# Causal mask of the attention probabilities: matmuls into the scores instead of selects after the exponential

## What was changed

All four exp parts get their causal mask on TensorE. After a bank's score matmuls, one more matmul (identity times a bf16 triangle of -1e30, broadcast over the heads of the bank) adds the mask to the diagonal blocks in PSUM, so the exponential gives 0 there. GpSimd's 64 selects are gone, and attend waits for the exponentials alone. A second mask tile is built at the start. The number of mask matmuls is 7 for a group of four heads, 112 in all; their shapes (64 of 128 columns, 32 of 256, 16 of 272) are those of the mask matmuls of the max steps. All five orders of steps are new; the number of warm transposes inside PE_ORDER goes from 65 to 22. In the diff of PE_ORDER only the lines with warm steps are shown, and of POOL_ORDER a piece.

```diff
 NEG_DMAS = NC * 16
 EXP_PARTS = [(0, 0, 2), (0, 2, 2), (1, 0, 4), (2, 0, 4)]
+MASKED_ON_PE = [0, 1, 2, 3]
+MASKED_ON_POOL = [part for part in range(len(EXP_PARTS)) if part not in MASKED_ON_PE]
 WARM_UP = 33
...
 PE_ORDER = [
-    (("first",), (0, 1)), (("tok", 1, 1), (2,)), (("tok", 1, 0), (3,)), (("warm", 0, 11), (4,)), (("tok", 2, 0), (0,)),
...
-    (("xnT", 2, 0), (1,)), (("warm", 0, 16), (0,)), (("max", 0, 2, 0, 2), (6, 7)), (("xnT", 2, 1), (0,)),
-    (("warm", 1, 2), (5,)), (("max", 0, 1, 0, 4), (4, 5)), (("max", 0, 2, 4, 2), (2, 3)), (("max", 0, 0, 0, 8), (6, 7)),
...
-    (("max", 1, 1, 0, 4), (0, 1)), (("max", 1, 2, 4, 2), (6, 7)), (("exp", 0, 1, 0), (4, 5)), (("warm", 2, 2), (2,)),
...
-    (("max", 1, 2, 8, 2), (0, 1)), (("attend", 0, 2), (4,)), (("qk", 3, 0), (0,)), (("warm", 1, 6), (6,)),
...
-    (("attend", 2, 0), (5,)), (("warm", 2, 7), (6,)), (("max", 3, 1, 0, 4), (2, 3)), (("max", 3, 1, 4, 4), (0, 1)),
...
-    (("hT", 5, 1), (3,)), (("hT", 5, 0), (4,)), (("warm", 3, 4), (5,)), (("warm", 3, 6), (6,)), (("xT", 8), (2,)),
...
-    (("xT", 10), (3,)), (("warm", 4, 5), (6,)), (("hT", 6, 0), (4,)), (("hT", 6, 1), (5,)), (("gu", 9, 0), (0,)),
...
-    (("hT", 8, 0), (0,)), (("dn", 7), (1,)), (("warm", 5, 3), (6,)), (("hT", 9, 0), (4,)), (("warm", 6, 3), (6,)),
...
+    (("first",), (0, 1)), (("tok", 1, 0), (2,)), (("tok", 1, 1), (3,)), (("warm", 0, 6), (4,)), (("tok", 2, 1), (0,)),
...
+    (("warm", 1, 2), (6,)), (("wturn", 0), (3,)), (("v", 1, 1), (4,)), (("qk", 1, 1), (5,)), (("bias",), (0,)),
...
+    (("qk", 2, 2), (0,)), (("wturn", 3), (1,)), (("neg", 0, 0), (4,)), (("warm", 2, 3), (5,)),
...
+    (("max", 1, 0, 0, 8), (4, 5)), (("max", 1, 1, 4, 4), (6, 7)), (("warm", 3, 2), (3,)),
...
+    (("gu", 8, 0), (0,)), (("gu", 8, 1), (1,)), (("gu", 8, 2), (2,)), (("xT", 10), (3,)), (("warm", 4, 2), (4,)),
...
+    (("warm", 5, 3), (4,)), (("hT", 9, 0), (6,)), (("warm", 6, 4), (4,)), (("dn", 8), (1,)), (("hT", 9, 1), (6,)),
...
 POOL_ORDER = [
...
-    ("exp", 0, 1, 1), ("exp", 0, 1, 3), ("w out", 3), ("exp", 0, 1, 0), ("exp", 0, 1, 2), ("exp", 0, 0, 2), ("w y", 4),
-    ("exp", 0, 0, 3), ("exp", 0, 0, 1), ("exp", 0, 0, 0), ("last", 2, 1), ("exp", 0, 3, 0), ("exp", 0, 3, 1),
-    ("w out", 4), ("exp", 0, 3, 2), ("neg", 1, 0), ("exp", 0, 3, 3), ("exp", 0, 2, 3), ("exp", 0, 2, 0),
-    ("exp", 0, 2, 1), ("exp", 0, 2, 2), ("w y", 5), ("neg", 1, 1), ("w out", 5), ("exp", 1, 0, 1), ("exp", 1, 1, 2),
...
+    ("last", 2, 0), ("w out", 3), ("w y", 4), ("neg", 1, 0), ("w out", 4), ("w y", 5), ("w out", 5), ("neg", 1, 1),
+    ("w y", 6), ("w out", 6), ("rest", 3, 1), ("rest", 3, 0), ("last", 3, 1), ("last", 3, 0), ("neg", 2, 0),
+    ("x2 root", 0), ("w y", 7), ("x2 y", 0), ("w out", 7), ("x2 out", 0), ("neg", 2, 1), ("x2 root", 1), ("neg", 3, 0),
+    ("x2 y", 1), ("x2 out", 1), ("m y", 0), ("neg", 3, 1), ("m t", 0), ("m y", 1), ("m out", 0), ("m t", 1),
...
     mask_qk = sb("mask_qk", [P, P], BF16)
+    mask_kq = sb("mask_kq", [P, P], BF16)
...
-        for m, v in ((ident, 0.0), (identb, 0.0), (mask_qk, 0.0), (minus_half, -0.5), (eps, EPS),
+        for m, v in ((ident, 0.0), (identb, 0.0), (mask_qk, 0.0), (mask_kq, 0.0), (minus_half, -0.5), (eps, EPS),
                      (addend, ADDEND)):
             pool.memset(m[:], v).then_inc(zeroed, 1)
-        pool.wait_ge(zeroed, 6)
+        pool.wait_ge(zeroed, 7)
         for m in (ident, identb):
             pool.affine_select(out=m[:], in_=m[:], compare_op=ALU.not_equal, fill=1.0, base=0,
                                pattern=[[-1, P]], channel_multiplier=1).then_inc(made, 1)
         pool.affine_select(out=mask_qk[:], in_=mask_qk[:], compare_op=ALU.is_ge, fill=MASKED, base=0,
                            pattern=[[-1, P]], channel_multiplier=1).then_inc(made, 1)
+        pool.affine_select(out=mask_kq[:], in_=mask_kq[:], compare_op=ALU.is_ge, fill=MASKED, base=0,
+                           pattern=[[1, P]], channel_multiplier=-1).then_inc(made, 1)
         for v in maxima:
             pool.memset(v[:], 0.0).then_inc(cleared, 1)
         pool.wait_ge(cleared, IMAGES + len(maxima))
@@ -1339,11 +1331,16 @@
                 for x in range(per):
                     h = 4 * q + h0_ + a * per + x
                     ins = pe.matmul(to[0:rows, a, x * w:(x + 1) * w], kst[i % 2][0:ROWS + NPART, h, slice(*KEYS[kc])],
-                                    qst[i % 2][0:ROWS + NPART, h, KEYS[kc][0]:T], start=x == 0, stop=x == per - 1,
-                                    skip_group_check=True)
+                                    qst[i % 2][0:ROWS + NPART, h, KEYS[kc][0]:T], start=x == 0,
+                                    stop=x == per - 1 and part not in MASKED_ON_PE, skip_group_check=True)
+                if part in MASKED_ON_PE:
+                    ins = pe.matmul(to[0:rows, a, 0:per * w].rearrange("p (h w) -> p h w", w=w)[:, :, 0:rows],
+                                    identb[0:rows, 0:rows],
+                                    mask_kq[0:rows, 0:rows].unsqueeze(1).to_broadcast([rows, per, rows]),
+                                    start=False, stop=True, skip_group_check=True)
             return ins
 
-        pe.wait_ge(made, 3)
+        pe.wait_ge(made, 4)
 
         first = banks_of[PE_STEPS[0]][0]
         for _ in range(WARM_UP):
@@ -1414,7 +1411,7 @@
                 exp_scores(step).then_inc(exp_ready.sem, 1)
             elif kind == "attend":
                 i, q = of
-                pe.wait_ge(*masked.by_all(over(i, q, range(len(EXP_PARTS)))))
+                pe.wait_ge(*exp_done.by_all(over(i, q, MASKED_ON_PE)))
                 pe.wait_ge(*v_done.by_all(over(i, range(NC))))
                 for kc in range(NC):
                     rows = rows_of(kc)
```

More of the change, by code:

```diff
@@ L199 @@
[L199 to L203, removed]
@@ L214 @@
[L214 to L218, removed]
@@ L219 @@
[L219 to L228, removed]
@@ L234 @@
[L234 to L243, removed]
@@ L244 @@
-    (("gu", 2, 0), (2,)), (("exp", 3, 0, 0), (4, 5)), (("proj", 2, 1), (3,)), (("proj", 2, 0), (0,)),
[6 rows of a table removed]
-    (("attend", 3, 2), (1,)), (("hT", 2, 0), (0,)), (("turn", 3, 1), (1,)), (("turn", 3, 2), (2,)),
[13 rows of a table removed]
+    (("first",), (0, 1)), (("tok", 1, 0), (2,)), (("tok", 1, 1), (3,)), (("warm", 0, 6), (4,)), (("tok", 2, 1), (0,)),
+    (("xnT", 0, 0), (1,)), (("xnT", 0, 1), (2,)), (("tok", 2, 0), (3,)), (("qk", 0, 3), (1,)), (("qk", 0, 2), (2,)),
+    (("qk", 0, 0), (4,)), (("qk", 0, 1), (5,)), (("tok", 3, 0), (0,)), (("v", 0, 1), (1,)), (("v", 0, 2), (5,)),
@@ new lines @@
+    (("max", 0, 2, 14, 2), (4, 5)), (("exp", 0, 0, 0), (2, 3)), (("exp", 0, 1, 0), (6, 7)), (("exp", 0, 1, 1), (0, 1)),
+    (("max", 1, 2, 10, 2), (2, 3)), (("max", 1, 2, 6, 2), (4, 5)), (("exp", 0, 1, 2), (6, 7)),
+    (("exp", 0, 0, 2), (0, 1)), (("exp", 0, 1, 3), (4, 5)), (("max", 1, 1, 12, 4), (6, 7)), (("wturn", 4), (0,)),
+    (("neg", 0, 1), (1,)), (("max", 1, 2, 2, 2), (4, 5)), (("max", 1, 0, 8, 8), (2, 3)), (("v", 2, 2), (1,)),
+    (("max", 1, 1, 8, 4), (6, 7)), (("exp", 0, 0, 3), (4, 5)), (("max", 1, 2, 12, 2), (2, 3)), (("attend", 0, 1), (0,)),
@@ new lines @@
+    (("exp", 0, 3, 0), (4, 5)), (("exp", 0, 0, 1), (2, 3)), (("max", 1, 2, 4, 2), (6, 7)), (("exp", 0, 3, 2), (4, 5)),
+    (("exp", 0, 3, 1), (2, 3)), (("max", 1, 2, 0, 2), (6, 7)), (("wturn", 5), (0,)), (("max", 1, 1, 0, 4), (4, 5)),
+    (("attend", 0, 0), (2,)), (("exp", 0, 2, 0), (6, 7)), (("exp", 0, 2, 1), (4, 5)), (("v", 2, 1), (0,)),
+    (("exp", 0, 2, 3), (6, 7)), (("exp", 0, 2, 2), (2, 3)), (("exp", 0, 3, 3), (4, 5)), (("neg", 1, 0), (6,)),
+    (("v", 2, 0), (7,)), (("xnT", 3, 1), (6,)), (("attend", 0, 3), (4,)), (("wturn", 6), (5,)), (("xnT", 3, 0), (6,)),
@@ new lines @@
+    (("max", 1, 2, 14, 2), (2, 3)), (("attend", 0, 2), (4,)), (("qk", 3, 0), (6,)), (("exp", 1, 0, 1), (2, 3)),
+    (("max", 1, 2, 8, 2), (4, 5)), (("exp", 1, 1, 1), (0, 1)), (("turn", 0, 2), (7,)), (("exp", 1, 1, 2), (2, 3)),
+    (("turn", 0, 0), (0,)), (("exp", 1, 0, 3), (4, 5)), (("turn", 0, 1), (1,)), (("exp", 1, 0, 2), (2, 3)),
+    (("qk", 3, 3), (0,)), (("exp", 1, 0, 0), (4, 5)), (("neg", 1, 1), (7,)), (("exp", 1, 1, 3), (2, 3)),
+    (("turnback", 0, 1), (1,)), (("qk", 3, 2), (7,)), (("turnback", 0, 0), (4,)), (("attend", 1, 0), (5,)),
@@ new lines @@
+    (("max", 2, 0, 0, 8), (2, 3)), (("proj", 0, 0), (4,)), (("max", 2, 2, 14, 2), (0, 1)), (("qk", 3, 1), (2,)),
+    (("max", 2, 1, 0, 4), (4, 5)), (("exp", 1, 1, 0), (0, 1)), (("max", 2, 2, 2, 2), (6, 7)),
+    (("max", 2, 1, 4, 4), (2, 3)), (("max", 2, 2, 0, 2), (4, 5)), (("attend", 1, 1), (0,)),
+    (("max", 2, 2, 6, 2), (2, 3)), (("exp", 1, 2, 1), (4, 5)), (("exp", 1, 3, 0), (0, 1)),
+    (("max", 2, 2, 4, 2), (6, 7)), (("exp", 1, 3, 2), (2, 3)), (("exp", 1, 2, 0), (4, 5)), (("proj", 0, 1), (0,)),
@@ new lines @@
+    (("exp", 1, 3, 1), (2, 3)), (("max", 2, 1, 12, 4), (6, 7)), (("exp", 1, 3, 3), (0, 1)), (("wturn", 7), (4,)),
```

(76 more changed lines are left out.)

105 lines of the change are left out of this document (22 added, 83 removed), and 100 rows, old and new, of tables (ACT_ORDER, DVE_ORDER, PE_ORDER, POOL_ORDER).

## The computation

```python
h = tok(x, W, b)                      # 16x16 patches -> 196 rows of 256
h = concatenate([h, txt], axis=1)     # 196 + 128 = 324 rows
# attention, 16 heads of 16, on layernorm(h)
att = einsum('bhqd,bhkd->bhqk', q, k) / sqrt(16)
mask = tril(ones((324, 324), bool))
att = softmax(where(mask, att, -inf), axis=-1)
h = h + einsum('bhqk,bhkd->bhqd', att, v) @ Wo + bo
# gated MLP (256 -> 704 -> 256) whose operands go through a blockwise FP4 grid
h = h + fp4_linear(silu(fp4_linear(z, w_gate)) * fp4_linear(z, w_up), w_down)   # z = layernorm(h)
```

## Baseline

| | |
|---|---|
| time, median of 3 (range) | 244.32 us (243.75 to 255.35) |
| profiled execution, its own time | 244.54 us |
| span of its slowest core | 242.7 us |
| spans of the 8 cores | 240.6 to 242.7 us |
| granted TensorE clock, mean by core | 0.993 to 1.000 |
| PE busy | 224.0 us (92%) |
| DVE busy | 191.6 us (79%) |
| POOL busy | 178.2 us (73%) |
| ACT busy | 160.2 us (66%) |

### One profiled run, no edit

One profiled execution on the slowest core, in us unless ns is written; L12 is line 12 of the kernel. 1 busy time (PEld: TensorE's weight loads), 2 busy tenths in 40 slices (PEclk: granted clock), 3 DMA queues, 4 the chain that ended last, 5 costly groups with the idle time before them and its releaser, 6 DMA issues.

```text
span 242.7 us, 5815 instructions; the slowest of 8 cores (240.6 to 242.7 us)
## 1 busy us (share of the span) xinstructions
PE 224.0 (92%) x1979; PEld 188.0 (77%) x1979; DVE 191.6 (79%) x387; ACT 160.2 (66%) x319; POOL 178.2 (73%) x246
## 2 busy tenths in 40 slices
...
GB/s 131 259 294 254 13 210 134 132 179 97 18 33 46 149 167 67 3 26 237 150 84 118 5 78 46 49 10 22 27 139 16 0 45 47 43 0 37 0 22 68
...
## 3 DMA queue, kind: packets, MB, share of 16 engines
...
## 4 chain that ended last, share of the span: by engine, by line
PE 34%; POOL 18%; DVE 17%; DMA 9%; issue 9%; ACT 9%; SPq 3%; DVEq 0%; ACTq 0%; POOLq 0%
DMA region<-in_xT 7%; PE psum L1341 6%; POOL h L639 4%; PE psum L91 4%; PE psum L1324 4%; PE psum L92 4%; PE psum L93 4%; PE psum L1423 3%; PE psum L1506 3%; DVE m_amax L922 3%; PE psum L1314 2%; POOL h L843 2%; POOL region L634 2%; PE psum L1303 2%; DVE m_long L924 2%
## 5 line engine op out<-in xcount | busy, mean ns | idle before, releaser
L999 DVE TENSOR_REDUCE maxima<-psum 128x2 f32<-128x648 f32 (+2 forms) x56 | 45.3, 846 | 3.4 <-PE psum L1324 2.8
L1228 ACT ACTIVATE probs<-psum 128x648 f32<-128x648 f32 (+2 forms) x64 | 39.6, 659 | 9.8 <-PE psum L1341 9.5
L875 POOL TENSOR_SCALAR_AFFINE_SELECT probs<-probs 128x256 f32<-128x256 f32 (+2 forms) x64 | 32.8, 531 | 9.8 <-ACT probs L1228 9.5
L91 PE MATMUL psum<-gate_up,rounded 128*128 128x512 f32 (+3 forms) x90 | 33.0, 367 | 1.7 <-DVE rounded L86 1.2
L93 PE MATMUL psum<-gate_up,rounded 128*128 128x512 f32 (+3 forms) x90 | 31.5, 350 | 0.0
L92 PE MATMUL psum<-gate_up,rounded 128*128 128x512 f32 (+3 forms) x90 | 31.4, 349 | 0.0
L1324 PE MATMUL psum<-kst,qst 96*128 96x196 bf16 (+2 forms) x192 | 29.6, 249 | 0.2 <-DVE maxima L999 0.2
L1314 PE MATMUL psum<-mask_qk,identb 128*128 128x128 bf16 (+2 forms) x112 | 25.4, 244 | 1.9 <-DVE maxima L999 1.2
L91 PE MATMUL psum<-rounded 128*128 128x256 f32 (+2 forms) x82 | 26.1, 318 | 1.0 <-DVE maxima L999 0.6
L1341 PE MATMUL psum<-qst,kst 99*128 99x324 bf16 (+2 forms) x192 | 24.6, 250 | 2.4 <-ACT probs L1228 1.3
L1147 ACT ACTIVATE rounded<-psum 128x384 fp32r<-128x384 f32 (+2 forms) x49 | 20.2, 448 | 8.5 <-PE psum L1303 8.5
...
## 6 DMA issues: line engine op xcount, KB each, us to landing
...
```

Source lines behind the costliest of these rows:

```text
L91: pe.matmul(dst, a[0], b[0], start=start, stop=False)
L875: pool.affine_select(out=at, in_=at, compare_op=ALU.is_ge, fill=0.0, base=0, pattern=[[0, nh], [1, rows]], channel_multiplier=-1).then_inc ...
L999: dve.tensor_reduce(maxima[half][0:rows, c, at:at + nh].rearrange("p (a h) -> p a h", a=2), src, AX.X, ALU.max).then_inc(max_done.sem, 1)
L1228: act.activation(dst, pair(step)[0:rows, 0:banks, 0:nh // banks * w], ACT.Exp, scale=SCALE).then_inc(exp_done.sem, 1)
```

## Forecast, written ahead of the run

The prediction took TensorE as the limit where the change acts. It summed 244.3 + 9.2 (mask matmuls) - 2 (gaps closed) - 3.5 (warm transposes) = 248.0 us, shaded to 247.5 us, range 243.0 to 251.5 us.

## Measured

The kernel needs nearly the same time, 0.48% more.

| | before | after |
|---|---|---|
| time, median of 20 executions | 244.55 us | 245.47 us |
| ratio, 95% interval | | 1.0048 [1.0026, 1.0070] |
| PE busy, slowest core | 224.0 us | 226.0 us |
| PE idle (span less busy) | 18.7 us | 18.0 us |
| POOL busy | 178.2 us | 147.8 us |

The change makes the kernel slower by 0.5%, 1.2 us (0.0048 x 244.2), clear of the noise and within 2%. In some executions one die runs at a lower TensorE clock throughout; apart from the two medians of 20 in the table, every time, span and row here is of the other executions (their medians are 244.2 and 245.4 us), or of the other die's cores.

What follows compares the result with a forecast made beforehand.

Steps and rivals of the forecast that it cites:

- the cost of the mask matmuls: Attention core on TensorE: 112 added mask matmuls, priced by the distance to the next start, add 9.2 us.
- the credit for fewer warm transposes: TensorE, many at start and end: 43 removed warm transposes are at most 6 us, credited with 3 to 4 us.
- the gain from the new orders: Attention core: with GpSimd free, new orders can close perhaps 2 us of the gaps selects left before attend.
- The selects, at about 2 us with the gaps they left: GpSimd's 64 selects, 32.8 us, are not the limit; only their latency before attend counts, perhaps 2 us of gaps.
- 0.5 us in the tail: Tail of the kernel: lighter GpSimd load shades the sum slightly down, from 248.0 to 247.5 us.
- The strongest way to the other side: Chain through exponential, select and the MLP's GpSimd and VectorE steps is the limit; freeing GpSimd gives about 241 us.

## Looking back

### Why the prediction had the direction right and the size wrong

The prediction named 247.5 us, 3.2 us slower; measured were 245.5 us, 1.2 us slower. The direction and the range held. The size was off: the cost of the mask matmuls (9.2 us) and the credit for fewer warm transposes (3.5 us) were each too large by about 3.5 us, with opposite signs, and the gain from the new orders was put too low. That the first two errors cancelled is luck.

The runs behind this, with their times and, as the firmer number where there is one time only, the mean span of their cores:

| kernel | time | mean core span (cores) |
|---|---|---|
| before: selects, old orders, 65 warm transposes | 244.6 us | 241.2 us (56) |
| no mask, old orders, 65 warm | 242.9 us (one) | 240.7 us (36) |
| mask matmuls, old orders, 65 warm | 248.6 us (one) | 246.6 us (38) |
| mask matmuls, old orders, 22 warm | 248.6 us | 246.0 us (34) |
| after: mask matmuls, new orders, 22 warm | 245.5 us | 242.3 us (152) |
| no mask, new orders, 22 warm | 243.7 us (one) | 240.8 us (24) |
| before, beside the two below | 243.8 us | 241.0 us (102) |
| after, each mask matmul twice | 250.1 us | 246.7 us (32) |
| before with 22 warm | 244.0 us | 241.1 us (80) |

1. **Main cause of the outcome.** The mask matmuls cost TensorE time, and the freed GpSimd pays back little of it. With the mask alone moved and all orders and warm transposes as before, the kernel took 248.6 us against 244.6, +4.0 (+5.4 by mean core span): 5.7 us for the matmuls (248.6 against 242.9 with no mask at all) less what the selects had cost, 1.7 us (244.6 against 242.9). The new orders of steps then took back 3.1 us (248.6, with 22 warm transposes, to 245.5; 3.7 by mean core span), which leaves the small loss: 0.9 us by these times, 1.2 us by the ratio.
2. **The step that failed: the mask matmuls, put into the sum at 9.2 us.** The price per matmul from the distance of two starts, 0.06 us for 128 columns, was right: doubled in the kernel after, two take 0.11 us. What failed is the step from TensorE time to path time. The prediction charged every matmul in full, as if TensorE had no room; it had 18.7 us of idle time, and measured were 5.7 us in the old orders and 1.8 us in the new ones. Where less of it falls into idle time the price rises: the second set of 112 in the new orders added 4.7 us.
3. **The selects, at about 2 us with the gaps they left: right in kind.** Without selects and without any mask the old orders ran 1.7 us faster by one time, and 0.5 us by mean core span. So their 32.8 us of GpSimd time were not on the path, as the prediction said. That what did count was the latency before the attend step is its argument; no run isolated it. Its 2 us were meant for the orders as well, and there it fell short (point 5).
4. **43 fewer warm transposes, credited with 3.5 us: wrong.** They are worth next to nothing. The kernel before with 22 instead of 65 of these dummy transposes took 244.0 us against 243.8 (ratio 1.0021, interval 0.9983 to 1.0059), and with the mask on TensorE it was 248.6 us both ways, 0.6 us less by mean core span. Those looked at stood in a wait: cutting 16 to 3 before a wait for VectorE shortened them by 1.4 us and lengthened the wait by 1.2 us. The prediction saw that many stand in waits and still gave most of their time as a credit.
5. **The new orders: mis-sized.** The prediction gave them a part of 2 us and 0.5 us in the tail. They are worth 3.1 us with the mask on TensorE. Part is in the tail, from the last exp score matmul to the end, 69.2 us (244.0 - 174.8) against 70.7 in the old orders; the rest is before it. Without a mask they gain nothing (243.7 against 242.9 us; mean core spans of 240.8 and 240.7), so they are no better as such. In them the added matmuls took 4.7 us of TensorE's idle time (22.7 to 18.0), and in the old ones 2.0 us (17.8 to 15.8).
6. **The strongest way to the other side**, that freeing 32.8 us of GpSimd shortens a chain through it to 241 us, fell. The chain did have 18% of GpSimd before, but with the selects gone in the old orders it still had 18%. Its largest lines were, before and then, two quantisation steps of the MLP and the bias added to h.

Left open: which of the moved steps lets the mask matmuls fall into idle time. The five lists changed together, and none was tried alone. The two prices of the mask matmuls, 5.7 and 1.8 us, were taken at different numbers of warm transposes (65 and 22), but that does not explain them: at 22 in the old orders, putting the matmuls in place of the selects still cost 4.6 us (244.0 to 248.6). There TensorE's idle time from 60 to 170 us went from 6.3 to 4.1 us, in the new orders from 6.8 to 2.7 us. So the sum of the idle time does not decide either. Open is also how much of the last 1.2 us is the mask's: part of it may be lost clock, which the last section shows.
